# Scatter-adds of the experts' results issued in pairs, shared rows merged by a 0/1 matrix

### Which function is being tuned?

```python
def _moe_forward(x, router_w, w_gate, w_up, w_down, ws_gate_up, ws_down):   # E, K, F, C = 64, 8, 192, 128
    T = x.shape[0]                                                          # 64 * 165 tokens
    probs = jax.nn.softmax(x @ router_w.T, axis=-1)
    topk_w, topk_ids = jax.lax.top_k(probs, K)
    topk_w = topk_w / jnp.sum(topk_w, axis=-1, keepdims=True)
    flat_e, flat_w, tok = topk_ids.reshape(-1), topk_w.reshape(-1), jnp.arange(T * K) // K
    ...                                    # pos: place of a token in its expert; only the first C = 128 count
    xb = x_buf[:E * C].reshape(E, C, -1)
    h = silu(einsum('ecd,edf->ecf', xb, w_gate)) * einsum('ecd,edf->ecf', xb, w_up)
    y = einsum('ecf,efd->ecd', h, w_down)
    contrib = y[safe] * (flat_w * valid)[:, None]
    routed = segment_sum(contrib, tok, num_segments=T)
    return routed + shared
```

### Which lines change?

Experts are taken in pairs (2j, 2j+1). For each pair DVE scales the identity by the token numbers of expert 2j (`DIAG`), PE multiplies it by ones into `bM`, so that every partition holds that list as a row, and DVE compares it with the token numbers of expert 2j+1. The result is a 0/1 matrix `SAME` and, as a sum over each row, `twice`. A token that both experts hold is handled so: PE multiplies `SAME` by the second's `Y`, DVE adds that product to the first's `Y`, and the second's row is redirected to a spare row of `out` through a new table `ids_a`. Both scatter-adds of a pair are then issued one behind the other, after both of the pair before have landed; two gathers, eight and nine experts ahead of 2j, are issued behind them. `bR` shrinks to one PSUM bank, since `bM` takes the other.

```diff
...
         TE = [reuse(E[n], [FC, NF, CAP]) for n in range(2)]
+        IDF = reuse(X[0], [CAP, NE])
+        AWAY = reuse(X[0], [CAP, NE])
+        DIAG = reuse(X[0], [CAP, CAP])
+        SAME = reuse(X[1], [CAP, CAP])
+        twice = reuse(X[1], [CAP, 1])
+        ids_a = reuse(X[2], [CAP, NE]).bitcast(u32)
...
         bS, bT, bI, bF, bX, bY = banks[0:3], banks[3], banks[4], banks[5], banks[6], banks[7]
-        bG, bU, bD, bR = (bX, bS[0]), (bY, bS[1]), (bF, bS[2]), (bT, bI)
+        bG, bU, bD, bR, bM = (bX, bS[0]), (bY, bS[1]), (bF, bS[2]), bT, bI
...
             sem(what) for what in ("s_er", "s_ex", "s_gu", "s_te", "s_he", "s_down", "s_y", "s_add")]
+        s_diag2, s_idrow, s_same, s_moved, s_shared, s_sum = [
+            sem(what) for what in ("s_diag2", "s_idrow", "s_same", "s_moved", "s_shared", "s_sum")]
...
             for k in range(EB):
-                body(k, k)
+                body(k, k, k // 2)
             with eng.Fori(1, NE // EB - 1) as n:
                 for k in range(EB):
-                    body(n * EB + k, k)
+                    body(n * EB + k, k, n * (EB // 2) + k // 2)
             for k in range(EB):
-                body(NE - EB + k, k)
+                body(NE - EB + k, k, (NE - EB + k) // 2)
...
             def add(e):
-                pool.wait_ge(s_y, e + 1)
-                if e:
-                    pool.wait_ge(s_add, 16 * e)
-                gated()
-                pool.indirect_dma_start(out, bass.IndirectOffsetOnAxis(ids_t[:, e:e + 1], 0), Y[e % EB][:, :], None,
+                pool.indirect_dma_start(out, bass.IndirectOffsetOnAxis(ids_a[:, e:e + 1], 0), Y[e % EB][:, :], None,
                                         compute_op=ALU.add).then_inc(s_add, 16)
...
+            def add_pair(j):
+                pool.wait_ge(s_moved, j + 1)
+                pool.wait_ge(s_sum, j + 1)
+                if j:
+                    pool.wait_ge(s_add, 32 * j)
+                gated()
+                add(2 * j + 1)
+                add(2 * j)
             stored(pool)
-            for e in range(EB - 1):
+            for e in range(EB):
                 gather(e)
-            for e in range(NE):
-                add(e)
-                if e + EB - 1 < NE:
-                    gather(e + EB - 1)
+            for j in range(NE // 2):
+                add_pair(j)
+                for e in (2 * j + EB, 2 * j + EB + 1):
+                    if e < NE:
+                        gather(e)
             pool.wait_ge(s_add, 16 * NE)
...
                 ahead(act, s_gu, 2 * e - 2, e - 2 if known(e) else e)
-                act.activation(XE[k % 2][:, :, :], chunks(bR[k % 2], KC, P), ACT.Copy).then_inc(s_ex, 1)
+                act.activation(XE[k % 2][:, :, :], chunks(bR, KC, P), ACT.Copy).then_inc(s_ex, 1)
...
-            def expert(e, k):
+            def expert(e, k, j):
                 if not known(e) or e + 1 < NE:
...
             dve.tensor_copy(ids_t[:, :], bI[:, 0:NE]).then_inc(s_idt, 1)
-            dve.wait_ge(s_idt, 2)
+            dve.tensor_copy(IDF, bI[:, 0:NE]).then_inc(s_idt, 1)
+            dve.tensor_copy(ids_a, bI[:, 0:NE]).then_inc(s_idt, 1)
+            dve.wait_ge(s_idt, 4)
+            gated()
+            dve.tensor_scalar(AWAY, IDF, tokf[:, 0:1], float(IMG), ALU.subtract, ALU.add).then_inc(s_idt, 1)
+            dve.wait_ge(s_idt, 5)
+            dve.tensor_scalar(AWAY, AWAY, -1.0, None, ALU.mult).then_inc(s_idt, 1)
+            dve.wait_ge(s_idt, 6)
...
-            def expert(e, k):
+            def column(e):
+                return bass.ds(e, 1)
+            def diagonal_of(e):
+                gated()
+                dve.tensor_scalar(DIAG, IDENT[:, :], IDF[:, column(e)], None, ALU.mult).then_inc(s_diag2, 1)
+            def same_tokens(e, j):
+                dve.wait_ge(s_idrow, j + 1)
+                gated()
+                dve.tensor_scalar(SAME, bM[:, D:D + CAP], IDF[:, column(e)], None, ALU.is_equal, ALU.add,
+                                  accum_out=twice).then_inc(s_same, 1)
+            def moved_away(e, j):
+                dve.wait_ge(s_same, j + 1)
+                gated()
+                dve.tensor_scalar(ids_a[:, column(e)], AWAY[:, column(e)], twice, IDF[:, column(e)], ALU.mult, ALU.add)\
+                    .then_inc(s_moved, 1)
+            def sum_of_both(k, j):
+                dve.wait_ge(s_shared, j + 1)
+                dve.tensor_tensor(Y[k][:, :], Y[k][:, :], bM[:, 0:D], ALU.add).then_inc(s_sum, 1)
+            def expert(e, k, j):
                 if not known(e) or e + 1 < NE:
                     hidden(e + 1, k + 1)
+                if k % 2 == 0:
+                    if not known(e) or e >= 2:
+                        sum_of_both((k - 2) % EB, j - 1)
+                    diagonal_of(e)
+                else:
+                    same_tokens(e, j)
+                    moved_away(e, j)
                 dve.wait_ge(s_down, e + 1)
-                ahead(dve, s_add, 16 * (e - EB + 1), e - EB if known(e) else e)
+                ahead(dve, s_add, 32 * (j - EB // 2 + 1), e - EB if known(e) else e)
                 dve.tensor_scalar(Y[k][:, :], bD[k % 2][:, 0:D], XG[k][:, bass.ds(e + D, 1)], None, ALU.mult).then_inc(s_y, 1)
...
             experts(dve, expert)
+            sum_of_both((NE - 2) % EB, NE // 2 - 1)
...
                 for c in range(KC):
-                    last = pe.transpose(chunks(bR[k % 2], KC, P)[:, c, :],
+                    last = pe.transpose(chunks(bR, KC, P)[:, c, :],
                                         XG[k][:, 0:D].rearrange("p (n c) -> p c n", c=KC)[:, c, :], IDENT[:, :])
...
-            def expert(e, k):
+            def ids_row(j):
+                pe.wait_ge(s_diag2, j + 1)
+                ahead(pe, s_sum, j, j - 1 if known(j) else j)
+                pe.matmul(bM[:, D:D + CAP], ONES[:, :], DIAG, start=True, stop=True).then_inc(s_idrow, 1)
+            def shared(k, j):
+                pe.wait_ge(s_same, j + 1)
+                pe.wait_ge(s_y, 2 * j + 2)
+                pe.matmul(bM[:, 0:D], SAME, Y[k][:, :], start=True, stop=True).then_inc(s_shared, 1)
+            def expert(e, k, j):
                 if not known(e) or e + 1 < NE:
                     gate_up(e + 1, (k + 1) % EB)
+                if k % 2:
+                    ids_row(j)
                 if not known(e) or e + 2 < NE:
                     rows(e + 2, (k + 2) % EB)
+                if k % 2 == 0 and (not known(e) or e >= 2):
+                    shared((k - 1) % EB, j - 1)
                 down(e, k)
...
             experts(pe, expert)
+            shared((NE - 1) % EB, NE // 2 - 1)
```

More of the change, by code:

```diff
@@ L773, in add @@
             def add(e):
-                pool.wait_ge(s_y, e + 1)
-                if e:
-                    pool.wait_ge(s_add, 16 * e)
+                pool.indirect_dma_start(out, bass.IndirectOffsetOnAxis(ids_a[:, e:e + 1], 0), Y[e % EB][:, :], None,
+                                        compute_op=ALU.add).then_inc(s_add, 16)
+            def add_pair(j):
[3 more added lines that the diff above has]
+                    pool.wait_ge(s_add, 32 * j)
                 gated()
-                pool.indirect_dma_start(out, bass.IndirectOffsetOnAxis(ids_t[:, e:e + 1], 0), Y[e % EB][:, :], None,
-                                        compute_op=ALU.add).then_inc(s_add, 16)
+                add(2 * j + 1)
+                add(2 * j)
             stored(pool)
-            for e in range(EB - 1):
+            for e in range(EB):
                 gather(e)
-            for e in range(NE):
-                add(e)
-                if e + EB - 1 < NE:
-                    gather(e + EB - 1)
+            for j in range(NE // 2):
[3 more added lines that the diff above has]
+                        gather(e)
             pool.wait_ge(s_add, 16 * NE)
```

### What did one profiled run look like?

One profiled execution on the slowest core, in us unless ns is written; L12 is line 12 of the kernel. 1 busy time (PEld: TensorE's weight loads), 2 busy tenths in 40 slices (PEclk: granted clock), 3 DMA queues, 4 the chain that ended last, 5 costly groups with the idle time before them and its releaser, 6 DMA issues. The chain is left out here.

```text
span 3227.4 us, 81090 instructions
## 1 busy us (share of the span) xinstructions
PE 2638.8 (82%) x21777; PEld 2097.4 (65%) x21777; DVE 2551.2 (79%) x11421; ACT 2482.0 (77%) x11137; POOL 2207.5 (68%) x4328
## 2 busy tenths in 40 slices
PE   4688988988888888888888988888888888637774
PEld 3566766766666676666666766666766666437664
DVE  1798999989899899889899898988999888613221
ACT  2998988988888888889888898888989889301110
POOL 3467777777777777777777777777777777544554
PEclk8799999999999999999999999999999999858897
DMA  2001000001010000110000000101011000037774
GB/s 60 11 24 23 19 23 20 20 24 24 18 24 20 23 22 17 24 24 20 22 20 23 22 19 20 24 20 24 18 24 24 19 18 17 7 78 187 178 187 84
DMA packets 184206, 118.99 MB, mean 37 GB/s; under 512 B 100304, under 2 KB 175244, under 8 KB 183724
## 3 DMA queue, kind: packets, MB, share of 16 engines
q1 hardware_dynamic: 149356, 94.33, 10.6%
q0 software_dynamic: 34368, 19.34, 4.0%
HBM read 66.81 MB, written 33.40 MB: 31 GB/s over the span
## 5 line engine op out<-in xcount | busy, mean ns | idle before, releaser
L843 ACT ACTIVATE JK<-S,thr 128x165 f32<-128x165 f32 x2688 | 1120.5, 422 | 23.2 <-POOL thr L607 16.6
L664 POOL DMA_INDIRECT slot_token<-TOKI,SLOT x512 | 545.7, 1066 | 225.0 <-issue 193.7
L645 POOL TENSOR_SCALAR X<-S,nt 128x165 f32<-128x165 f32 x1344 | 590.4, 456 | 76.0 <-DVE LIST L1106 67.0
L831 ACT ACTIVATE E<-bank,nb 128x165 f32<-128x165 f32 x1344 | 517.0, 407 | 96.4 <-POOL cnt L627 78.6
L843 ACT ACTIVATION_READ_ACCUMULATOR JK<-S,thr 128x1 f32 x2688 | 512.3, 191 | 0.0
L1223 DVE SCALAR_TENSOR_TENSOR PR<-S,TV,E 128x165 f32<-128x165 f32 x1344 | 457.1, 395 | 0.0
L1031 DVE TENSOR_SCALAR_CACHE_REDUCE S<-bank 128x165 f32<-128x165 f32 x1344 | 361.5, 318 | 67.4 <-PE bank L1573 34.7
L1106 DVE MAX8 LIST<-X 128x8 f32<-128x165 f32 x1344 | 351.1, 316 | 5.4
L1589 PE MATMUL bank<-IDENT,PR 128*128 128x128 f32 x1344 | 224.3, 284 | 126.9 <-DVEq L1214 69.5
L1096 DVE TENSOR_TENSOR X<-X,flip 128x495 int32<-128x495 int32 x448 | 297.6, 665 | 0.0
L1593 PE MATMUL bank<-IDENT,PR 128*37 128x128 f32 x1408 | 293.3, 291 | 0.0
(11 more groups left out here) (201 smaller groups left out, 6633.1 us busy)
## 6 DMA issues: line engine op xcount, KB each, us to landing
S<-in_w_gate SPq DMA_DIRECT2D x64, 192.0 KB
S<-in_w_up SPq DMA_DIRECT2D x64, 192.0 KB
E<-in_w_down SPq DMA_DIRECT2D x64, 192.0 KB
x_rows<-X SPq DMA_DIRECT2D x64, 160.0 KB
H<-in_txt SPq DMA_DIRECT2D x64, 128.0 KB
QA<-QT SPq DMA_DIRECT2D x512, 10.3 KB
QB<-QT SPq DMA_DIRECT2D x512, 10.3 KB
out<-OT SPq DMA_DIRECT2D x64, 128.0 KB
```

The source lines that it names most:

```text
L645: last = pool.tensor_scalar(X[n % DEEP][:, t % GROUP, :], S[r % 2][:, t, :], nt[r % 2][:, t:t + 1], DOWN, ALU.add, ALU.mult)
L664: pool.indirect_dma_start(slot_token, bass.IndirectOffsetOnAxis(SLOT[r % 2][:, 0, k:k + 1], 0), TOKI[r % 2][:, :], None, bounds_check=SLOT ...
L831: act.activation(E[r % 2][:, t, :], chunks(bS[g % 3], GROUP, T)[:, t % GROUP, :], ACT.Exp, bias=nb[:, t:t + 1], scale=-1.0, accum_out=sz[: ...
L843: act.activation(JK[:, t % 4, :], S[r % 2][:, t, :], ACT.Sign, bias=(t0, t1)[n][:, t:t + 1], scale=-1.0, accum_out=(c0, c1)[n][:, t:t + 1] ...
```

### How fast was the old version?

| what | before |
|---|---|
| time, median of 3 runs | 3138.24 us (3135.48 to 3142.18) |
| span of the profiled execution | 3227.4 us |
| time from the first gather (2897.7 us) to the span's end | 329.7 us |
| scatter-adds (L778), expert stage | 64 |
| busy over the span | PE 82%, DVE 79%, ACT 77%, POOL 68% |
| mean granted TensorE clock | 0.925 of full |

### What happened to the run time?

Faster: a run takes 2.3% less time than it did.

The changed kernel takes 3063.49 us (median of 4, 3060.94 to 3065.95) against 3136.86 us (median of 4) for the kernel before beside it: ratio 0.9774, 95% interval 0.9756 to 0.9793.

What follows compares the result with a forecast made beforehand. The bound was to move from POOL's scatter-add chain to PE and DMA: 8.3 to 8.6 us a pair, 32 pairs from about 2906 to 3176 us, plus about 10 us, ending near 3186 instead of 3227; time 3098 us, range 3082 to 3122.

Steps and rivals of the forecast that it cites:

- 40 us were forecast: Whole kernel: the span ends near 3186 instead of 3227 us, 40 us less; chance of faster 0.92.
- The serial scatter-adds bound the stage before: Expert stage, POOL: one add every 4.73 us, 1.58 us issue and 3.15 us wait for landing, is the bound.
- The chain itself would fall to 6.4 to 7.7 us for a pair: POOL's scatter-adds: two issues and one wait of 3.2 to 4.5 us per pair, where 9.5 us were needed.
- The bound would move to PE, at 8.3 us or more for a pair: Expert stage: PE at 3.76 us an expert, 7.5 us a pair, plus new products, becomes the bound; 8.3 to 8.6 us taken.
- forecast: 0.8 us: New PE products per pair: a 128-column one of about 0.3 us and a 256-column one of about 0.5 us.
- The forecast's 32 pairs from 2906 to 3176 us: Expert stage: 32 pairs run from about 2906 to near 3176 us; the ending adds about 10 us.
- The DMA engines would need 7.3 us for a pair: Expert stage: DMA asks for 0.77 of 9.5 us, just below PE, so some waits for weights and gathers are likely.
- DVE's operations would fit: Expert stage: DVE's four small operations, about 1.3 us a pair, fit, since it is busy 14.5 of 50 us.
- The strongest counter-case: DMA queue: adds don't overlap, gathers reach PE late, a pair takes 10 us, time 3153 us; slower had chance 0.04.

### Why the time fell by 73 us where 40 us were forecast

The main cause: before the change each scatter-add waited for the landing of the one before it, so 64 landings stood in a row, one add every 4.9 us. The change puts two in flight, and a pair takes 7.46 us instead of 9.82 us. Over the 31 steps that is 73 us. The first add comes 6 us later behind the first gather (18.8 against 12.6 us), because a pair has to be complete and merged, and the last add, which follows its partner closely, gives back 3 us; the stage from the first gather to the end went from 329.5 to 259.8 us. With the landing of the first add waited for again ahead of the second, and all else kept, the kernel took 3140.21 us, 1.0022 of before: that wait alone decides.

Point by point:

- *The serial scatter-adds bound the stage before.* Right: the kernel with one add in flight, extra work and all, kept the old pace, 9.88 us for two.
- *The chain itself would fall to 6.4 to 7.7 us for a pair.* Right: 7.46 us in the first profile, though 7.87 us in a second one on another chip. It is made of 1.9 us from first to second add and some 5.5 us from the second to the next pair. At the kernel's end, with little other traffic, that last part is 4.67 us; with most weight loads left out it is 4.87 us and a pair takes 6.74 us.
- *The bound would move to PE, at 8.3 us or more for a pair.* This step failed, and it is nearly the whole error: the landing stayed the bound. The step priced an expert at 3.76 us, the mean of a 40 us window at the start of the stage (2910 to 2950 us), called PE's pace before the buffers are full. PE had used up the rows gathered in advance within the first half of that window. The same trace shows it, by the first products of the experts:

```profile
2922.13 0.40 PE L1739 MATMUL bank<-IDENT,PR 128*128 128x128 f32 x2
...
2924.97 0.40 PE L1739 MATMUL bank<-IDENT,PR 128*128 128x128 f32 x2
...
2928.85 0.50 PE L1739 MATMUL bank<-IDENT,PR 128*128 128x128 f32 x2 [0.86 <-DMA PR<-x_rows,ids_t]
...
2933.61 0.51 PE L1739 MATMUL bank<-IDENT,PR 128*128 128x128 f32 x2 [1.59 <-DMA PR<-x_rows,ids_t]
...
2940.45 0.70 PE L1739 MATMUL bank<-IDENT,PR 128*128 128x128 f32 x2 [3.69 <-DMA PR<-x_rows,ids_t]
```

Up to 2924.97 us the experts follow at 2.85 us each; three of the next four wait for their gathers, and so for the chain of adds that the change shortens. PE's own price is two times 2.85 us and 0.65 us for the merging products (forecast: 0.8 us), 6.35 us for a pair. With half of the outputs sent to a scratch tensor, so that no pair waited for the one just before it, PE ran without a pause at 6.40 us. The mis-sized term is thus 8.3 us against 6.4 us, and it hid the chain's 7.46 us, which is the larger of the two. The forecast's 32 pairs from 2906 to 3176 us are 8.44 us each; 7.46 us in their place is 31 us less. The start and the end of the stage took 3 us more than the forecast gave them, so its stage of 288 us became 259.8 us.
- *The DMA engines would need 7.3 us for a pair.* Wrong as a floor. It scaled a busy share of 0.77. The kernel with half of the outputs in a scratch tensor moved the same bytes in 6.40 us for a pair, at 278 GB/s where a window of the changed kernel shows 241 GB/s.
- *DVE's operations would fit.* Right: without the merging on PE and DVE, which leaves half of the sum out, the time was no shorter (0.9781 of before against 0.9774 for the changed kernel), and with PE's merging product done twice it was the same (0.9772).
- *The strongest counter-case, that two adds don't overlap in the queue and gathers then hold PE up.* It did not happen: the second add started 1.9 us behind the first and made the pair 2.6 us longer than one add's 4.9 us. PE still waited 25 us for gathers in all, but issuing them a pair earlier bought nothing (3073.33 us).

PE's waits also made the products behind them dearer. In the second profile of the kernel before, PE waited 3.77 us for a gather, and the next expert ran at a granted clock of 0.50 (1.2 of 2.4 GHz): its sixteen products with the gate and up weights took 3.62 us, where they took 1.91 us at 1.00. In the forecast's own window one expert took 3.46 us for them, behind the wait of 3.69 us. The mean of the window holds this as well. The clock of that window was 0.91; in the middle of the stage of the kernels where PE never paused, it was 1.00.

The Trainium skill, on the page Perfetto Trace Analysis under Identifying the Most-Contended Engine, warns that TensorE's matmul busy share is no good measure of how near a kernel is to the engine's limit, because pipelined matmuls look smaller in the trace. The trace agrees that the records are no measure, though here they overlap and come out larger: the records of one expert add up to 3.3 us (0.40, 1.03 and 1.91 us) where start to start it is 2.85 us.

The same page, under DMA Instruction — SWDGE (GPSIMD), says that the record of such a transfer ends when its descriptors have been generated, not when the data have moved. The trace agrees that it ends long before the landing: the add's record is 1.57 us long, and the next add, which waits for the landing, starts 4.7 us after the start of the first.

What stays open is how the 5.5 us from second add to next pair divide into DMA work, the write to DRAM and the wait's own reaction. Nor is it shown why the landing is slower under load. It is not the weights alone: in the kernel with one add in flight, an add with no gather behind it let the next one go after 4.2 us beside the weight loads (4.1 us at the kernel's end), one with two gathers behind it after 5.6 us (4.7 us at the end); and with most weight loads left out it was 4.7 us with two gathers behind it. The slowdown thus shows where gathers and weight loads come together. The changed kernel's pace differed between its two profiles (7.46 and 7.87 us), and the cause of that wasn't sought.

What was left in the changed kernel was still the landing. With each expert merged into the one before it, and two adds always in flight, two experts took 7.01 us, PE was full, and the kernel took 3047.86 us beside 3071.86 us for the changed kernel on the same chip.

### What carries over to other kernels?

When a chain of waits falls away, price the next bound from start-to-start spacings taken where that engine has all its inputs, not from a window's mean: the mean already holds the waits of the chain that goes. If transfers must be serial only because their rows may coincide, removing the coincidences on an idle engine buys back most of a landing for each transfer taken out of the chain (2.4 us for a pair here, where the wait behind one issue was 3.15 us). Here a sliding window of two did better than pairs: the adds no longer waited for a landing, and PE's own work set the pace.

### What did the runs show of the hardware?

- Two accumulating indirect transfers of 128 rows of 1 KB overlap: from start to next start one took 4.5 us and two took 6.5 us at the kernel's end, with little other traffic, and 4.9 us and 7.5 us over the whole stage, beside gathers and weight loads. Next to nothing is added at the end but the second one's issue (1.9 us).
- The DMA share of a window can stand at 1.03 with 278 GB/s, where the same kernel with one more wait had 0.93 and 241 GB/s. A share of 0.93 was not the end of what the engines gave.
- Issuing the accumulating transfer held POOL for 1.57 us, a gather of more bytes (160 KB against 128 KB) for 0.98 us.
- A column of 128 numbers read with a step of 0 as the stationary matrix, against the identity, gave the numbers as a row on every partition, at the same record time (0.39 us) as the product of ones with a scaled diagonal, and saves DVE's 0.3 us for the diagonal.
- The sixteen products of one expert with the gate and up weights took 1.91 us at a granted clock of 1.00 and 3.62 us at 0.50, behind a wait of 3.77 us.
